# A selective-scan stage on one core: y summed on the other axis by fp32 transposes, and every second drive made by ScalarE and TensorE

## The chip, the cores and the metric

The kernel runs on one core of one Trainium2 chip. The metric is the device time of one execution in microseconds, lower is better. A core has five engines with queues of their own, which meet through semaphores: TensorE (PE in the rows, its weight loads PEld), VectorE (DVE), ScalarE (ACT), GpSimd (POOL) and SyncE (SP), which here only issues transfers.

## What is computed

The reference is a chain of small layers over x of 8 sequences x 128 tokens x 128 features. The part that matters is a state-space layer, run forwards and backwards:

```python
dt = softplus(einsum('blr,dr->bld', x_dbl[..., :8], Wdt) + bdt)
Bv, Cv = x_dbl[..., 8:40], x_dbl[..., 40:]          # 32 states
A = -exp(Alog)
def step(h, ins):                                    # 256 channels x 32 states
    dt_t, B_t, C_t, u_t = ins
    h = exp(dt_t[..., None] * A) * h + (dt_t * u_t)[..., None] * B_t[:, None, :]
    return h, einsum('bdn,bn->bd', h, C_t)
y = ys + uc * Dp
y = y * silu(z)
return einsum('bld,ed->ble', y, Wout)
```

Before it stands an expert layer, behind it a recurrent layer, an LSTM, and an attention and expert tail. The change touches the scan and what stands in its slots.

## The kernel before, in words

The scan works on a half of the batch (4 sequences, 512 tokens) and one direction at a time: four passes, of 32 steps each, one step for one state n. A step g (0 to 127) treats 256 channels as two halves h of 128 partitions, so its tensors are 128 x 1024 in fp32 (128 x 2 x 512). It has five parts:

- the decay exp(dt*A), by ScalarE in two instructions, written to a pair of PSUM banks, AB[g % 2];
- the drive dt*u*B, by GpSimd (`drive`), from dt*u and a row of B that a transfer has spread over the partitions (`Brow`);
- the recurrence, by VectorE in one scan instruction (`scan`), from the decay in PSUM and the drive in SBUF;
- the product of the state with C (`product`), in 23 of 32 steps by VectorE, with C spread into a PSUM bank by TensorE (`spread_c`), and in the 9 of list `lent` by GpSimd, with C from a transfer (`Crow`);
- the sum over states (`add_y`): TensorE multiplies the identity with the product and lets PSUM accumulate, a matmul of 512 columns for each h.

`dBu` (drive), `hst` (state) and `hC` (product) are rings of three. The rows call their parts mid and ring, p (a spent weight area) and ring, and hC.

Beside the steps stands side work. In slot m = g % 32 each engine also does one piece of the front of the next pass (convolution taps, z, dt, B and C) and of the back of the last one (gate, output projection, norm): `side_pe`, `side_act`, `side_pool`, `side_dve`. The front and back share PSUM bank XB, one piece after the other. The order on each engine is that in which the loops are written: in iteration g, TensorE does `spread_c(g-1)`, `add_y(g-2)` and the side piece; ScalarE `decay(g+1)` and the side piece; GpSimd `drive(g+2)`, `product(g)` if lent, and the side piece; VectorE `scan(g)`, `product(g-1)` if kept, and the side piece. A decay of step g waits for scan g-2, which frees its banks; a scan waits for both decays, its drive and the product of step g-3.

Of the kernel before, what the change touches and what calls it, by code (L numbers as in the profile page):

```python
# [58 lines left out]
def build(nc, pack0, pack1, conf, conb, rows, out):  # L59
    ctx = ExitStack()  # L60
    with ctx:
# [56 lines left out]
        class Router:  # L118
# [145 lines left out]

        k_yz, k_o, k_sq, k_cen, k_var, k_rstd, k_n, k_fuse, k_x1 = (
            sem("back_" + n) for n in ("yz", "o", "sq", "cen", "var", "rstd", "n", "fuse", "x1"))

# [21 lines left out]
        def side_pe(eng, m, cb, cf):  # L289
            X = turn_bank(cf, m)  # L290
            if cf is not None:
# [23 lines left out]
                elif m in (15, 17):  # L315
# [5 lines left out]
                    else:  # L321
                        eng.wait_ge(f_spv, 2 * cf + 2)
                    eng.matmul(X, w("WinzT_" + tag)[:, h * 128:(h + 1) * 128],
                               uin[d][:, th * HB:(th + 1) * HB, DC - 1:], start=True, stop=True).then_inc(f_zp, 1)
# [11 lines left out]
                elif m in (21, 22):  # L336
# [4 lines left out]
                               start=False, stop=True, skip_group_check=True).then_inc(f_sub, 1)  # L341
                elif m in (13, 14):
                    h = m - 13
                    if h == 0 or cf == 0:
                        eng.wait_ge(f_dtr, cf + 1)
                    else:
                        eng.wait_ge(f_spv, 2 * cf + 1)
                    eng.matmul(X, w("WdtP_" + tag)[0:BD, h * 128:(h + 1) * 128], dtr[:, :], start=True,
                               stop=True).then_inc(f_dtp, 1)
            if cb is not None:  # L350
                if m in (23, 24):
                    h = m - 23
                    if h == 0:
                        eng.wait_ge(k_yz, 2 * cb + 2)
                        eng.wait_ge(prep_pool, POOL_BACK)
# [6 lines left out]
                    mm = eng.matmul(X, WoC[:, cb % 2, h, :], yz[:, h, :], start=(h == 0), stop=(h == 1))  # L362
                    if h:
                        mm.then_inc(k_o, 1)
                elif m == 25:
                    eng.wait_ge(k_sq, cb + 1)
                    eng.wait_ge(k_cen, cb + 1)
                    eng.matmul(X, meanw, sq[:, :], start=True, stop=True).then_inc(k_var, 1)
                elif m in (29, 30) and cb % 2 == 1:
                    i = m - 29  # L370
                    if i == 0:
                        eng.wait_ge(k_rstd, 2 * cb + 1)
                    eng.wait_ge(k_n, cb + i)
                    mm = eng.matmul(X, WfG[:, i, :], lnout[i][:, :], start=(i == 0), stop=(i == 1))
                    if i:
                        mm.then_inc(k_fuse, 1)

        def side_act(eng, m, cb, cf):

            X = turn_bank(cf, m)  # L380
            if cf is not None:
# [27 lines left out]
                elif m in (21, 22):  # L409
                    eng.wait_ge(f_sub, 2 * cf + m - 20)  # L410
                    eng.activation(bc3[:, par, :], X[0:96, :], ACT.Copy).then_inc(f_part, 1)
                elif m in (13, 14):
# [25 lines left out]
            if cb is not None:  # L438
                if m == 24:
# [4 lines left out]
                elif m == 25:  # L444
# [3 lines left out]
                elif m == 26:  # L448
# [24 lines left out]
        def normalise(eng, m, cb):  # L473
            if m == 28:
# [50 lines left out]
        r0 = Router("r0")  # L525
# [3 lines left out]
        mG, mS = mid[:, 0:2, :], mid[:, 2:4, :]  # L529
# [331 lines left out]
        with nc.Block() as block:  # L861
# [29 lines left out]
            def _(eng):  # L891
# [29 lines left out]
                for g in range(ALL):  # L921
                    c, m = divmod(g, NS)
                    if g - 1 in kept:
                        spread_c(g - 1)
# [697 lines left out]
```

## Time and profile before

| | before |
|---|---|
| time, median of 3 runs | 830.12 us (829.1 to 830.42) |
| the profiled execution, its own time | 829.65 us |
| its span | 827.9 us |
| first scan starts, last scan starts | 89.3 us, 502.5 us |
| busy: PE, DVE, ACT, POOL | 668.0, 624.1, 353.0, 489.1 us |
| mean granted TensorE clock | 0.789 of full speed |

The scan stage is one half of the span. Everything ahead of it, and the recurrent layers and the tail behind it, stand unchanged in the diff. Busy shares of the whole span mix these stages, so the sections below read the scan stage alone.

### The profile page before, as it was taken

What the parts mean: (1) busy time and instruction counts of PE and PEld (TensorE: products, weight loads), DVE (VectorE), ACT (ScalarE), POOL (GpSimd) and SP (SyncE); (2) the same over time, 40 slices, a digit from 0 to 9 for tenths busy, and PEclk for the clock granted to TensorE, in tenths of its full rate; (3) what the DMA queues carried; (4) which work ended last, traced back from release to release, by engine and by line L of the source; (5) the groups of instructions that cost most, each with busy time, mean ns of one, the idle gap of its engine ahead of it and who ended that gap; (6) DMA issues with size and microseconds to landing.
All of it is one profiled execution on the core that took longest, in us unless ns stands there. A gap on an engine that the chain in (4) does not pass through costs nothing. (4 is left out here: it accounts for less than half of the span.)

```text
span 827.9 us, 12503 instructions
## 1 busy us (share of the span) xinstructions
PE 668.0 (81%) x4188; PEld 389.1 (47%) x4188; DVE 624.1 (75%) x1564; ACT 353.0 (43%) x855; POOL 489.1 (59%) x346
## 2 busy tenths in 40 slices
PE   7997688768888688888686787788899899998754
PEld 4332233223333233333222232777788888887643
DVE  3432799979999799998999995145667676676756
ACT  2426455834557445574344353233333333333221
POOL 0550899999999999999999991000113031130323
PEclk9999599999999999999999999555555555555555
DMA  9002233324333233432334320000000000000000
GB/s 366 21 0 70 88 115 108 102 74 126 107 120 102 63 120 115 118 102 62 123 100 127 101 69 0 1 2 2 2 2 6 2 5 5 2 4 2 5 5 6
DMA packets 26159, 52.81 MB, mean 64 GB/s; under 512 B 2928, under 2 KB 4080, under 8 KB 25712
## 3 DMA queue, kind: packets, MB, share of 16 engines
q1 hardware_dynamic: 26096, 52.02, 19.7%
q8 instruction: 33, 0.54, 0.3%
q14 instruction: 30, 0.25, 0.1%
HBM read 50.96 MB, written 1.05 MB: 63 GB/s over the span
## 5 line engine op out<-in xcount | busy, mean ns | idle before, releaser
L912 PE MATMUL PS<-hC,cf 128*128 128x512 f32 x512 | 257.0, 625 | 55.7 <-DVE hC L1008 29.6
L947 ACT ACTIVATE PS<-dt,Aneg 128x512 f32<-128x512 f32 x256 | 165.6, 681 | 139.1 <-DVE p L1018 91.7
L974 POOL TENSOR_TENSOR mid<-dtu,Brow 128x1024 f32<-128x1024 f32 x86 | 202.1, 2366 | 11.2 <-DVE dtu L468 11.2
L1018 DVE TENSOR_TENSOR_SCAN p<-PS,mid 128x1024 f32<-128x1024 f32 x86 | 195.6, 2281 | 13.0 <-issue 9.9
L912 PEld LDWEIGHTS PS<-hC,cf 128*128 128x128 f32 x512 | 96.2, 197 | 177.8 <-issue 82.3
L1425 PE MATMUL PS<-hp,Wh 128*128 128x8 f16 x2540 | 93.5, 170 | 31.6 <-DVE hp L1501 29.3
L1425 PEld LDWEIGHTS PS<-hp,Wh 128*128 128x128 bf16 x2540 | 84.9, 106 | 51.5 <-DVE hp L1501 47.4
L1018 DVE TENSOR_TENSOR_SCAN ring<-PS,ring 128x1024 f32<-128x1024 f32 x42 | 95.7, 2278 | 6.9 <-issue 5.3
L974 POOL TENSOR_TENSOR ring<-dtu,Brow 128x1024 f32<-128x1024 f32 x42 | 99.4, 2367 | 0.9 <-DVE ring L1018 0.9
L1460 ACT ACTIVATE gt<-PS 128x32 f32<-128x32 f32 x128 | 25.2, 197 | 128.4 <-PE PS L1425 126.9
L1329 POOL TENSOR_TENSOR tail_conv<-tail_conv,tail_pass 128x128 f32<-128x128 f32 x7 | 3.3, 465 | 125.8 <-DVE tail_pass L1294 125.8
L1381 PE MATMUL PS<-hr,p 128*128 128x8 f32 x254 | 73.3, 362 | 2.6 <-ACT hr L1467 2.5
L1008 DVE TENSOR_TENSOR hC<-p,PS 128x1024 f32<-128x1024 f32 x60 | 71.7, 1195 | 0.5 <-DVE p L1018 0.5
L1381 PEld LDWEIGHTS PS<-hr,p 128*128 128x128 f32 x254 | 63.9, 312 | 3.7 <-ACT hr L1467 3.5
L901 PE MATMUL PS<-bc,cb 96*128 96x512 bf16 x92 | 36.7, 399 | 35.1 <-DVE hC L1008 34.9
L1488 DVE SCALAR_TENSOR_TENSOR vv<-gt 128x16 f32<-128x16 f32 x128 | 22.5, 176 | 55.6 <-ACT gt L1460 54.0
L984 POOL TENSOR_TENSOR hC<-p,Crow 128x1024 f32<-128x1024 f32 x26 | 61.1, 2351 | 4.8 <-DVE p L1018 4.8
L1467 ACT ACTIVATE hr<-PS,p 128x8 f32<-128x8 f32 x128 | 34.2, 267 | 39.6 <-PE PS L1381 39.6
L901 PEld LDWEIGHTS PS<-bc,cb 96*128 96x128 bf16 x92 | 9.1, 99 | 83.4 <-DVE hC L1008 66.4
L1404 PE MATMUL PS<-x,WxLs 128*128 128x64 f32 x128 | 42.7, 438 | 0.0
L1311 POOL TENSOR_TENSOR tail_kvs<-tail_kv,dinv 128x128 f32<-128x128 f32 x7 | 3.5, 506 | 60.9 <-DVE tail_kv L1221 60.9
L1008 DVE TENSOR_TENSOR hC<-ring,PS 128x1024 f32<-128x1024 f32 x32 | 38.3, 1196 | 1.6 <-PE PS L901 1.6
(273 smaller groups left out, 971.5 us busy)
## 6 DMA issues: line engine op xcount, KB each, us to landing
Brow<-rows_bc SPq DMA_DIRECT2D x128, 256.0 KB, 3.2
Crow<-rows_bc SPq DMA_DIRECT2D x36, 256.0 KB, 3.3
p<-pack SPq DMA_DIRECT2D x1, 4133.0 KB, 17.2
cb<-conb SPq DMA_DIRECT2D x1, 1184.0 KB, 19.6
p<-pack SPq DMA_DIRECT2D x1, 1024.0 KB, 8.0
p<-pack SPq DMA_DIRECT2D x1, 528.5 KB, 3.9
rows_bc<-dtr SPq DMA_DIRECT2D x4, 128.0 KB, 2.4
y<-res SPq DMA_DIRECT2D x8, 64.0 KB, 1.6
```

What stands on the lines that cost most here:

```text
L901: eng.matmul(PS[:, CB, :], pick32[0:96, n * 128:(n + 1) * 128], bc3[:, c % 2, :], start=True, stop=True).then_inc(s_c, 1)
L912: eng.matmul(PS[:, YB[h], :], ident, hC[g % RING][:, h, :], start=(n == 0), stop=(n == NS - 1), skip_group_check=True).then_inc(s_y, 1)
L947: eng.activation(PS[:, AB[g % 2] + h, :], dt_[:, c % 2, h, :], ACT.Exp, scale=Aneg[:, c % 2, n + h * NS:n + h * NS + 1]).then_inc(s_da, 1)
L974: eng.tensor_tensor(dBu[g % RING], dtu[:, c % 2, :, :], Brow[:, g % 4, :].unsqueeze(1).to_broadcast([128, 2, HALF]), ALU.mult)\
L984: eng.tensor_tensor(hC[g % RING], hst[g % RING], Crow[:, j % 2, :].unsqueeze(1).to_broadcast([128, 2, HALF]), ALU.mult)\
L1008: eng.tensor_tensor(hC[g % RING], hst[g % RING], PS[:, CB, :].unsqueeze(1).to_broadcast([128, 2, HALF]), ALU.mult)\
L1018: eng.tensor_tensor_scan(flat(hst[g % RING]), flat(a), flat(dBu[g % RING]), 0.0, ALU.mult, ALU.add)\
L1381: eng.matmul(PS[:, RB[c % 2], s * B:(s + 1) * B], w("WhR"), hr[:, (t - 1) * B:t * B] if t else condT, start=False, stop=True, skip_group_c ...
L1404: eng.matmul(gates(c).rearrange("p (s g b) -> p s g b", g=G4, b=B)[:, :, g, :], WxLs[:, g * 128:(g + 1) * 128], x2[:, c * CHB:(c + 1) * CH ...
L1425: mm = eng.matmul(into(g), Wh3[:, i, g * 128:(g + 1) * 128], hp[:, (t - 1) % 2, part, :], start=False, stop=True, skip_group_check=True)
L1460: eng.activation(gt[:, t % 2, 0:G4, :], PS[:, LB[c % 2], s * G4 * B:(s + 1) * G4 * B] .rearrange("p (g b) -> p g b", b=B), ACT.Tanh, scale ...
L1467: eng.activation(hr[:, t * B:(t + 1) * B], PS[:, RB[c % 2], s * B:(s + 1) * B], ACT.Tanh, bias=w("bR")).then_inc(r_h, 1)
```

## The change

The sum y moves to the other axis. A product (channels on partitions) is cut into eight blocks of 128 x 128; each is the stationary operand of a matmul in transpose mode, with the identity as the moving one, and the eight accumulate in the same two banks with tokens on partitions. So z is computed with tokens on partitions as well, the skip term u*D becomes eight matmuls of 128 columns, and the gated y is transposed back by eight transposes and two copies (`back`) ahead of the output projection.

List `turned` holds every second step g, from g = 6. Its drive is made without GpSimd: dt*u is transposed once in a pass to `dtuT` (tokens on partitions, slots 27 and 28), as is B (`BT`, slot 12). Then ScalarE multiplies each of four sequences by its column of B (`scale_b`, four instructions of 128 x 256), and TensorE transposes the eight blocks back into the PSUM banks AB[g % 2] (`turn`). The decay of such a step goes to SBUF, into the ring `dBu`. The scan takes its operands the other way round.

`lent` grows from 9 to 17 of 32 steps. `Brow` has two buffers for four, `Crow` three for two. In cut form:

```diff
+                elif m in (27, 28):
+                    q = m - 27
+                    if q == 0:
+                        eng.wait_ge(f_dtu, cf + 1)
...
+                            mm = eng.transpose(X[:, at:at + 128],
+                                               dtu[:, cf % 2, h, (2 * q + b) * 128:(2 * q + b + 1) * 128], ident)
...
+                elif m in (27, 28):
+                    q = m - 27
+                    eng.wait_ge(f_dt_t, 2 * cf + q + 1)
+                    pos(eng, s_st, staged(cf))
+                    eng.activation(dtuT[:, 2 * q:2 * q + 2, :], X.rearrange("p (b i) -> p b i", i=DI), ACT.Copy)\
+                       .then_inc(f_dT, 1)
...
-        lent = [g for g in range(ALL) if g % NS in (1, 4, 7, 9, 12, 15, 17, 24, 30)]
+        lent = [g for g in range(ALL) if g % NS in (0, 2, 4, 5, 6, 8, 10, 12, 13, 14, 16, 18, 20, 21, 24, 28, 30)]
         kept = [g for g in range(ALL) if g not in lent]
+        turned = [g for g in range(6, ALL) if g % 2 == 0]
+        driven = [g for g in range(ALL) if g not in turned]
...
-                    for h in range(2):
-                        eng.matmul(PS[:, YB[h], :], ident, hC[g % RING][:, h, :], start=(n == 0), stop=(n == NS - 1),
-                                   skip_group_check=True).then_inc(s_y, 1)
...
+                    for q in range(2):
+                        for b in range(2):
+                            for h in range(2):
+                                at = b * DI + h * 128
+                                mm = eng.matmul(PS[:, YB[q], at:at + 128],
+                                                hC[g % RING][:, h, (2 * q + b) * 128:(2 * q + b + 1) * 128], ident,
+                                                start=(n == 0 and at == 0), stop=(n == NS - 1), is_transpose=True,
+                                                skip_group_check=True)
+                        mm.then_inc(s_y, 1)
...
+                def turn(g):
+
+                    j = turned.index(g)
+                    pos(eng, s_h, g - 1)
+                    for b in range(HB):
+                        eng.wait_ge(s_st, 2 * j + b // 2 + 1)
+                        for h in range(2):
+                            mm = eng.transpose(PS[:, AB[g % 2] + h, b * 128:(b + 1) * 128],
+                                               stage[(2 * j + b // 2) % 4][:, b % 2, h * 128:(h + 1) * 128], ident)
+                    mm.then_inc(s_tu, 1)
...
-                    pos(eng, s_h, g - 1)
-                    eng.activation(PS[:, AB[g % 2] + h, :], dt_[:, c % 2, h, :], ACT.Exp,
+                    pos(eng, s_h, g - 2 if g in turned else g - 1)
+                    eng.activation(dBu[g % RING][:, h, :] if g in turned else PS[:, AB[g % 2] + h, :],
...
+                    for b in range(HB):
+                        ac = eng.activation(stage[(2 * j + b // 2) % 4][:, b % 2, :], dtuT[:, b, :], ACT.Identity,
+                                            scale=BT[:, c % 2, b, n:n + 1])
...
+                    if g + 3 in turned:
+                        scale_b(g + 3)
...
-                    if g + 2 < ALL:
+                    if g + 2 in driven:
                         drive(g + 2)
```

What the diff does to the order is seen best in three places. TensorE in pass 0, slots 15 to 17 (L323 and L327 are z, L901 and L976 the spread of C, L912 and L990 the sum y). Before:

```order
L323 MATMUL PS<-uin_r,p 128x512
L912 MATMUL PS<-hC,cf 128x512 x2
L901 MATMUL PS<-bc,cb 128x512
L912 MATMUL PS<-hC,cf 128x512 x2
L323 MATMUL PS<-uin_r,p 128x512
```

In the changed kernel, at the same place:

```order
L327 MATMUL PS<-p,uin_r 128x256 x2
L976 MATMUL PS<-bc,cb 128x512
L990 MATMUL PS<-cf,hC 128x128 x8
L1012 MATMUL PS<-cf,p 128x128 x8
L990 MATMUL PS<-cf,hC 128x128 x8
L327 MATMUL PS<-p,uin_r 128x256 x2
```

Each pair of wide matmuls of L912 is now eight narrow ones with the product as stationary operand, and `turn` (L1012) puts eight more ahead of every second sum.

ScalarE in pass 0, slots 13 to 18 (L947 and L1045 are decays, the others but L1060 the front's dt and z). Before:

```order
L947 ACTIVATE PS<-dt,Aneg 128x512 x2
L416 ACTIVATE spl<-PS,p 128x512
L417 ACTIVATE spv<-PS,p 128x512
L947 ACTIVATE PS<-dt,Aneg 128x512 x2
L397 ACTIVATE th<-PS 128x512
L947 ACTIVATE PS<-dt,Aneg 128x512 x4
L397 ACTIVATE th<-PS 128x512
L421 ACTIVATE spe<-spl 128x512
```

In the changed kernel:

```order
L1045 ACTIVATE PS<-dt,Aneg 128x512 x2
L462 ACTIVATE spl<-PS,p 128x512
L463 ACTIVATE spv<-PS,p 128x512
L1045 ACTIVATE mid<-dt,Aneg 128x512 x2
L1060 ACTIVATE p<-dtuT,p 128x256 x4
L432 ACTIVATE th<-PS 128x512
L1045 ACTIVATE PS<-dt,Aneg 128x512 x2
L1045 ACTIVATE mid<-dt,Aneg 128x512 x2
L1060 ACTIVATE wrest<-dtuT,p 128x256 x2
L1060 ACTIVATE p<-dtuT,p 128x256 x2
L432 ACTIVATE th<-PS 128x512
L467 ACTIVATE spe<-spl 128x512
```

The four multiplications of `scale_b` (L1060) stand behind every second pair of decays, ahead of the side piece.

GpSimd in pass 0 around slots 21 to 25 (L974 and L1092 are drives, L984 and L1102 products, the others the front's dt and dt*u). Before:

```order
L974 TENSOR_TENSOR mid<-dtu,Brow 128x1024
L457 TENSOR_TENSOR spq<-spe,spq 128x1024
L974 TENSOR_TENSOR mid<-dtu,Brow 128x1024
L461 TENSOR_TENSOR spl<-spv,spl 128x1024
L974 TENSOR_TENSOR ring<-dtu,Brow 128x1024
L984 TENSOR_TENSOR hC<-p,Crow 128x1024
L465 TENSOR_TENSOR dt<-spl,spq 128x1024
L974 TENSOR_TENSOR mid<-dtu,Brow 128x1024
L468 TENSOR_TENSOR dtu<-uc,dt 128x1024
```

In the changed kernel:

```order
L1092 TENSOR_TENSOR ring<-dtu,Brow 128x1024
L1102 TENSOR_TENSOR hC<-p,Crow 128x1024
L507 TENSOR_TENSOR spq<-spe,spq 128x1024
L1092 TENSOR_TENSOR mid<-dtu,Brow 128x1024
L511 TENSOR_TENSOR spl<-spv,spl 128x1024
L1102 TENSOR_TENSOR hC<-p,Crow 128x1024
L515 TENSOR_TENSOR dt<-spl,spq 128x1024
L1092 TENSOR_TENSOR mid<-dtu,Brow 128x1024
L518 TENSOR_TENSOR dtu<-uc,dt 128x1024
```

Half of the drives have left the queue; what is left of this place is still a run of instructions with a product among them.

## Rows read from the trace of the kernel before

**Rows 1.** The page: tenths of busy time in 40 slices, and the granted clock.

```profile
PE   7997688768888688888686787788899899998754
DVE  3432799979999799998999995145667676676756
ACT  2426455834557445574344353233333333333221
POOL 0550899999999999999999991000113031130323
PEclk9999599999999999999999999555555555555555
```

**Rows 2.** Windows of passes 1 and 2: length, busy (instructions) by engine, clock, DMA, GB/s.

```profile
194.10:298.80 104.70, 84.84 (x196) 32.52 (x194) 99.85 (x63) 58.50 (x92) 104.30 (x47) 0.98 0.32 103
298.80:402.00 103.20, 86.40 (x195) 33.59 (x194) 97.82 (x61) 57.93 (x92) 103.14 (x47) 0.97 0.34 103
```

**Rows 3.** Timeline of VectorE and GpSimd in pass 2: start, length, instruction.

```profile
299.25 2.39 POOL L974 TENSOR_TENSOR ring<-dtu,Brow 128x1024 f32<-128x1024 f32 x1
300.96 1.20 DVE L1008 TENSOR_TENSOR hC<-p,PS 128x1024 f32<-128x1024 f32 x1
301.57 4.70 POOL L974 TENSOR_TENSOR mid<-dtu,Brow 128x1024 f32<-128x1024 f32 x2
302.07 2.28 DVE L1018 TENSOR_TENSOR_SCAN ring<-PS,ring 128x1024 f32<-128x1024 f32 x1
304.27 1.19 DVE L1008 TENSOR_TENSOR hC<-p,PS 128x1024 f32<-128x1024 f32 x1
351.20 0.66 DVE L500 SCALAR_TENSOR_TENSOR sz<-th,PS 128x512 f32<-128x512 f32 x1
351.78 2.28 DVE L1018 TENSOR_TENSOR_SCAN p<-PS,mid 128x1024 f32<-128x1024 f32 x1
```

**Rows 4.** Timeline and groups of ScalarE: decays, side pieces, narrower instructions.

```profile
254.14 1.30 ACT L947 ACTIVATE PS<-dt,Aneg 128x512 f32<-128x512 f32 x2
255.38 1.32 ACT L429 ACTIVATE spq<-spe,eps 128x512 f32<-128x512 f32 x2
L947 ACT ACTIVATE PS<-dt,Aneg 128x512 f32<-128x512 f32 x256 | 165.6, 681 | 139.1 <-DVE p L1018 91.7 <-DVE ring L1018 43.8 <-DVE dt L470 3.3
L1196 ACT ACTIVATE tail_tg<-PS 128x256 f32<-128x256 f32 x8 | 3.1, 382 | 6.0 <-PE PS L1150 6.0
L715 ACT ACTIVATE dscale<-cf,ldec 128x128 f32<-128x128 f32 x1 | 0.4, 401 | 0.0
```

**Rows 5.** ScalarE's waits in passes 1 and 2: total us, times, longest.

```profile
ACT th L390 <- PE PS L311: 9.8, 4, 2.7
ACT spl L416 <- PE PS L348: 6.7, 4, 2.7
ACT th L397 <- PE PS L323: 5.9, 4, 2.8
ACT th L442 <- PE PS L362: 5.7, 2, 2.8
```

**Rows 6.** Timeline of TensorE: the sum y, fp32 weight loads, and transposes of bf16.

```profile
269.99 1.88 PE L912 MATMUL PS<-hC,cf 128*128 128x512 f32 x4
22.42 0.62 PE L204 MATMUL PS<-cb,r_parts 128*24 128x128 bf16 x8
29.94 0.53 PEld L662 LDWEIGHTS PS<-p 128*128 128x128 f32 x4
533.79 1.83 PEld L1417 LDWEIGHTS PS<-H,WhLs 128*128 128x128 f32 x8
```

**Rows 7.** Windows with two levels of the clock, columns as in rows 2.

```profile
80.00:100.00 20.00, 10.32 (x13) 3.64 (x14) 15.04 (x10) 11.19 (x17) 13.11 (x6) 0.50 0.21 71
360.00:400.00 40.00, 33.56 (x75) 13.04 (x74) 34.91 (x22) 22.10 (x37) 39.94 (x19) 0.92 0.31 93
600.00:700.00 100.00, 92.26 (x1214) 84.56 (x1212) 68.98 (x452) 35.12 (x166) 16.87 (x36) 0.50 0.01 3
```

**Rows 8.** Timeline of the two ends of the scan stage.

```profile
86.89 4.65 POOL L974 TENSOR_TENSOR mid<-dtu,Brow 128x1024 f32<-128x1024 f32 x2 [11.22 <-DVE dtu L468]
89.34 4.59 DVE L1018 TENSOR_TENSOR_SCAN p<-PS,mid 128x1024 f32<-128x1024 f32 x2 [2.39 <-POOL mid L974]
502.55 2.28 DVE L1018 TENSOR_TENSOR_SCAN p<-PS,mid 128x1024 f32<-128x1024 f32 x1
```

## What the change was forecast to do

> **What bounds the kernel now.** I read the busy tenths of the page first [rows 1]. From the fifth slice to the twenty-fourth GpSimd stands at 8 or 9 tenths and VectorE at 7 to 9; ahead of that and behind it other engines carry the work, and the diff leaves those parts alone. So the question is what a pass of 32 steps costs. The windows of passes 1 and 2 [rows 2] answer it: of 104.7 and 103.2 us GpSimd is busy 104.3 and 103.14. It has no gap. VectorE follows with 99.9 and 97.8, TensorE with 84.8 and 86.4, ScalarE with 58. The reader is to see two engines close together: GpSimd is the bound by about 5 us a pass, so taking its load away alone would give only that; the rest must come from VectorE.
>
> The timeline gives the pace of one instruction behind another [rows 3]. A GpSimd product or drive of 128x1024 starts 2.32 us after the one before (299.25 to 301.57; the length shown, 2.39, overlaps). A scan takes 2.20 (302.07 to 304.27), a VectorE product 1.11 (300.96 to 302.07), a side piece of z 0.58 (351.20 to 351.78). Check on a pass before: GpSimd has 32 drives, 9 products and 4 side pieces, 45 x 2.32 = 104.4, which is the window. VectorE has 32 x 2.20 + 23 x 1.11 + about 4.1 of side pieces = 100.0.
>
> **The change, part by part.**
>
> GpSimd in passes 1 to 3 loses 16 drives and gains 8 products: 16 + 17 + 4 = 37 instructions, 85.8 us, and about 1.4 for the small ones, so 87.2 a pass.
>
> VectorE loses 8 products: 100.0 - 8 x 1.11 = 91.1 a pass. The scan reads one operand from PSUM and one from SBUF as before, only in exchanged places; I cost that at nothing.
>
> ScalarE gains four multiplications in 16 steps. No row shows 128x256 with a pointer scale. From below, the 382 ns of an instruction of 128x256 without one; from above, the 401 ns of 128x128 with one and 107 more for 128 further columns, 508 [rows 4]. Decays of 681 ns follow each other at 0.62 (254.14 to 255.38 is two), so consecutive ones overlap by 0.06; half the width takes off 0.21 and gives 0.40 each. That is 64 x 0.40 = 25.7 us a pass. With the copies of slots 12, 23, 24, 27 and 28 (2.6 us), ScalarE stands at 57.9 + 25.7 + 2.6 = 86.2 a pass, below VectorE, but it is a queue. In slots 13 to 22 it has 20 decays (12.3), five times `scale_b` (8.0) and 17 side instructions and a table load (11.7), 32.0 us, where VectorE needs ten steps of 2.85, 28.5. I charge 3.5 us there in three passes.
>
> TensorE loses the wide matmuls of L912: 128 in a pass at 0.43 ((1.88 - 0.59) / 3 [rows 6]), 55 us, and 8 spreads of C of about 0.4, so 86.4 becomes 28. It gains, a pass, 256 transposes for the sum, 128 for `turn` and 16 at the sides: 400. No row shows an fp32 transpose. Below: bf16 transposes follow each other at 0.057 ((0.62 - 0.22) / 7). Then a single fp32 weight load at 0.113 ((0.53 - 0.19) / 3). Above: an fp32 matmul here is two records of each kind, so two loads, 0.226; and at the half clock one load takes 0.214 ((1.83 - 0.33) / 7), two 0.43 [rows 6]. I take 0.113: 28 + 45 = 73 us a pass, with room under 91. TensorE becomes the bound beyond (91 - 28) / 400 = 0.158 each, and the gain is gone at (103.3 - 28) / 400 = 0.188.
>
> The Trainium skill (TensorE: Matmul & The Clock Gate, Terms) gives transpose mode as four times faster for fp32. By it a transpose would be a quarter of the 0.213 that 128 columns cost in two passes, 0.053 as an estimate, and TensorE would stand at 49 us; the sum is VectorE's either way.
>
> The hand-over of the bank. A turned step's drive goes to the banks that scan g-2 has just left, and scan g needs it one scan and mostly one product later, 2.20 + 1.11 = 3.3 us. Eight transposes at 0.113 and a start of 0.3 take 1.2, covered. Without that cover (at 0.43 each, 3.7 us) every second step would lose 0.4 us and more. Queued behind `turn` are the sum y and the side piece, for which ScalarE waits.
>
> GpSimd's load is uneven. In slots 4 to 6 it does product, drive, product, product, 9.3 us, and then drive 9, in the time in which VectorE can do four scans and one product; counting forward, scan g = 9 starts 0.6 us late. Slots 12 to 14 and 20 to 21 are like it. In slots 20 to 25 it has 10 instructions, 23.2 us, against about 17 of VectorE, and drive 27 comes 1.5 us late. I charge 3 us for three passes. In pass 0 steps 2 and 4 are still driven: up to product 6 it has 12 instructions from 86.89 on, to 114.7, when VectorE stands at scan 9 as well; drive 9 makes that 3 us. ScalarE's run overlaps with these in slots 12 to 22, so I take 16 of 3 x 3.5 + 3 x 3 = 19.5, and 3 for pass 0.
>
> The transfers: drives have two rows in place of four, products three in place of two. A driven step comes every 5.7 us, and a row lands in about 3 us; nothing is exposed.
>
> The ends. At the start, decay 0 now stands behind two copies of dt*u (slots 27 and 28 of the front of pass 0), each behind four transposes, at the half clock [rows 7]: dt*u is ready at 86.8, two times (0.9 transposes and latency + 0.6 copy) = 3.0, two decays 1.3, so first scan at about 91.6 in place of 89.34 [rows 8], +2.3. At the end, y goes back by two rounds of four transposes and a copy ahead of the projection: two times about 1.3, +2.7.
>
> **The sum.** The stage now runs from 89.34 to 502.55 + 2.28 [rows 8], 415.5 us. Then: 4 x 91.1 = 364.4, + 3 + 16 = 383.4, a stage shorter by 32.1. With + 2.3 + 2.7 the execution is 27.1 shorter: 829.65 - 27.1 = 802.6. The profiled execution lies 0.5 under the median of the runs, so **803 us**. By itself this case spans 790 (only a third of the runs of work is exposed, and the ends cost less) to 818 (all of them, and small waits between).
>
> **The rivals.**
>
> *TensorE's clock falls, and TensorE becomes the bound: slower.* For it: between 600 and 700 us TensorE is busy 92% with narrow matmuls, and the granted clock is 0.50, which is 1.2 GHz; between 80 and 100, half busy, the same; between 360 and 400, with wide matmuls at 84%, 0.92 of 2.4 GHz [rows 7]. After the change most of its instructions are narrow. Against: 128 columns are not the 8 of that tail. The price at the half clock: other work 28 x 2 = 56, transposes 400 x 0.214 = 86, together 142 a pass, 568 in four, so 829.65 + 568 - 415.5 = 982 at the worst; in half of each pass only, (91 + 142) / 2 x 4 = 466 and 19 for the rest, 899. With transposes at twice the bf16 pace, 0.114, it would be 56 + 46 = 102 a pass, near 835. It decides where TensorE passes 103 us a pass. The Trainium skill says the like (TensorE: Matmul & The Clock Gate, Part 4): transpose mode does not count as activity for the clock. By that rule the clock would fall in slots 23 to 31 at least. The trace has no fp32 transposes to show it. Chance 15%.
>
> *Two passes for each transpose at full clock: slower.* 28 + 400 x 0.226 = 118 a pass, 474, so 888 us. Chance 5%.
>
> *ScalarE keeps its waits: no gain.* It is a queue, and in passes 1 and 2 it waited for TensorE's side pieces: 28.1 us in the four rows shown, nearly 38 with the smaller ones, 19 a pass [rows 5]. Before, this was free, as decays had 139 us of idle time to give [rows 4]. Now 86.2 + 19 = 105 a pass in three passes, and 91 in the last, 406, with the 3 of pass 0 and 5 for the ends: 829.65 - 415.5 + 414 = 828. Against: a wait shrinks by as much as ScalarE comes later, and the side pieces of TensorE come sooner if the sum y costs 0.9 in place of 1.7 us. In part it gives 815 to 828. Chance 15%.
>
> *The forecast*, 790 to 818: 62%. The remaining 3% lie below it: faster pieces than I count, 780 to 790.
>
> **Numbers.** A measurement of this kernel tells about 0.2% (1.7 us) from no change. Faster: the forecast and what lies below it, 65%, and 7 of 15 for ScalarE's waits in part: 72%. The same: 5%, from the same rival. Slower: 23%, the clock, the two passes and 3 of 15. The range, 790 to 850, leaves out the 3% below and most of the clock and two-pass cases, about 17%; it takes in the bound of the narrow transposes at the half clock.
>
> **What would show it.** GpSimd at 84 to 90 us a pass and VectorE over 92% busy in the middle passes; L1060 at 0.45 to 0.51 us each; L990 following each other at about 0.11 and one record for each; scans of turned steps at 2.28 us still. The forecast is wrong if the scans wait for PE (L1012) or ACT (L1045), if the window of a pass exceeds 97 us, or if the clock of passes 1 to 3 is near 0.5 and TensorE is over 90% busy there.

## The result, and the profile after

| | before | after |
|---|---|---|
| time, median | 830.22 us (829.1 to 830.42, 4 runs) | 801.71 us (800.52 to 804.05, 4 runs) |
| ratio | | 0.9663, 95% interval 0.9639 to 0.9686 |
| span of the profiled execution | 827.9 us | 798.7 us |
| first scan starts, last scan ends | 89.34, 504.83 us | 92.21, 468.97 us |
| the stage between them | 415.5 us | 376.8 us |
| last scan's end to the first LSTM instruction (memset of `gt`) | 14.3 us | 20.8 us |

The change makes the kernel 28.5 us faster, where 27 were forecast. The page of the kernel after, tenths of busy time and the granted clock, answers to [rows 1]:

```profile
PE   7998488678787888878676866988989999898764
DVE  3422689999998999989999961345667667676756
ACT  2524679978899988998677823233333333333211
POOL 0550599998999989999799740000203113030322
PEclk9999699999998999989889985555555555555555
```

The stage now ends in the twenty-fourth slice, VectorE has the nines, and ScalarE has risen from mostly 4 or 5 tenths to mostly 7 to 9. The clock stays at 8 or 9 tenths inside the stage. The windows of passes 1, 2 and 3 after, each from the first scan of the pass to the first of the next, columns as in [rows 2]:

```profile
187.90:283.00 95.10, 77.68 (x483) 56.97 (x482) 91.11 (x55) 85.64 (x161) 87.27 (x40) 0.95 0.30 93
283.00:379.07 96.07, 79.20 (x492) 57.29 (x491) 92.09 (x55) 86.50 (x163) 88.66 (x40) 0.96 0.28 93
379.07:468.98 89.91, 63.80 (x419) 51.39 (x417) 88.17 (x50) 65.50 (x124) 76.82 (x34) 0.90 0.27 85
```

The order of the columns is TensorE, its weight loads, VectorE, ScalarE, GpSimd. Passes 1 and 2 cost 95.1 and 96.1 us in place of 104.7 and 106.4. (The second window of [rows 2] ends at 402.0, one scan before pass 3 begins at 405.20, so its 103.2 us are 31 steps; from 298.78 to 405.20 GpSimd is busy 106.36 of 106.42.) VectorE is busy 96% of them. The third line is pass 3, which has no front to prepare: 89.9 us. Pass 0, from 92.21 to 187.90, takes 95.7.

The new instructions, from the groups of their lines (least, median and longest in ns, first and last start):

```profile
L1060 ACT ACTIVATE p<-dtuT,p x184: 492/496/510, 100.1 to 457.9; 128x256 f32<-128x256 f32 x184
L1045 ACT ACTIVATE PS<-dt,Aneg x134: 667/678/696, 90.9 to 464.1; 128x512 f32<-128x512 f32 x134
L1045 ACT ACTIVATE mid<-dt,Aneg x82: 705/709/722, 106.8 to 460.7; 128x512 f32<-128x512 f32 x82
L990 PE MATMUL PS<-cf,hC x1024: 270/273/477, 98.2 to 471.7; 128*128 128x128 f32 x171
```

1024 matmul records for 128 steps of eight blocks: one record for each fp32 transpose. What a transpose costs behind another is read from a run of eight in the timeline of TensorE (start, length, instruction). In the first row the granted clock is 1.00 (window 466.82 to 467.90), in the second 0.50 (98.24 to 100.18):

```profile
466.82 1.09 PE L990 MATMUL PS<-cf,hC 128*128 128x128 f32 x8 [3.06 <-DVE hC L1126]
98.24 1.94 PE L990 MATMUL PS<-cf,hC 128*128 128x128 f32 x8 [4.77 <-POOL hC L1102]
```

One record alone takes 0.27 us, and 0.48 at the half clock (median and longest of the group above). So a transpose behind another costs (1.09 - 0.27) / 7 = 0.117 us at full clock and (1.94 - 0.48) / 7 = 0.21 at half.

The waits of the scans (total us, times), all passes together:

```profile
  ACT PS L1045: 14.0, 11
  issue: 3.9, 7
  POOL mid L1092: 1.3, 2
  ACT mid L1045: 1.0, 3
```

Of ScalarE's 14.0 us, 4.7 are the start of the stage. The rest sits in few places, which the timeline of VectorE shows. In pass 1 (passes 0 and 2 have the same three within 0.02):

```profile
249.67 2.29 DVE L1137 TENSOR_TENSOR_SCAN ring<-PS,ring 128x1024 f32<-128x1024 f32 x1 [1.18 <-ACT PS L1045]
255.90 2.29 DVE L1137 TENSOR_TENSOR_SCAN p<-PS,mid 128x1024 f32<-128x1024 f32 x1 [1.59 <-ACT PS L1045]
268.68 2.29 DVE L1137 TENSOR_TENSOR_SCAN ring<-PS,ring 128x1024 f32<-128x1024 f32 x1 [0.57 <-issue]
```

These are slots 21, 23 and 27. With 0.2 at slots 9 and 16 and 0.16 at slot 15 they make 3.9 us, and 91.1 + 3.9 is the pass. ScalarE's timeline ahead of the first of them:

```profile
241.12 0.63 ACT L467 ACTIVATE spe<-spl 128x512 f32<-128x512 f32 x1
241.77 1.28 ACT L470 ACT_TABLE_LOAD   x1
243.07 1.33 ACT L1045 ACTIVATE mid<-dt,Aneg 128x512 f32<-128x512 f32 x2
244.31 1.69 ACT L1060 ACTIVATE p<-dtuT,p 128x256 f32<-128x256 f32 x4
245.90 1.32 ACT L475 ACTIVATE spq<-spe,eps 128x512 f32<-128x512 f32 x2
247.13 1.32 ACT L478 ACTIVATE spq<-spq,eps 128x512 f32<-128x512 f32 x2
248.36 1.28 ACT L1045 ACTIVATE PS<-dt,Aneg 128x512 f32<-128x512 f32 x2
```

No row has idle time in brackets: ScalarE is not waiting, it is late. The decay for scan 21 stands behind four multiplications, four instructions of the front's dt and, ahead of them, a table load of 1.28 us, which is as long as the scan's wait; no run moves it. In all, the stage is VectorE's work (in the four passes 89.4 + 91.1 + 92.1 + 88.2 = 360.7) and about 16 us of waits of the scans inside it.

### The profile page after: what moved, and what is told of

It is laid out like the page before. It is cut to its first block and busy times, and to the rows that moved or that the text cites. A ratio compares the mean times of both kernels' runs of the same rounds, so it can differ in the third digit from the quotient of the medians.

```text
span 798.7 us, 14922 instructions
## 1 busy us (share of the span) xinstructions
PE 638.1 (80%) x5300; PEld 486.6 (61%) x5300; DVE 589.2 (74%) x1532; ACT 457.3 (57%) x1119; POOL 424.7 (53%) x317
## 5 line engine op out<-in xcount | busy, mean ns | idle before, releaser
L990 PE MATMUL PS<-cf,hC 128*128 128x128 f32 x1024 | 148.6, 293 | 26.8 <-POOL hC L1102 18.7
L990 PEld LDWEIGHTS PS<-cf,hC 128*128 128x128 f32 x1024 | 125.0, 151 | 62.2 <-POOL hC L1102 30.2
L1102 POOL TENSOR_TENSOR hC<-p,Crow 128x1024 f32<-128x1024 f32 x46 | 108.6, 2363 | 23.2 <-DVE p L1137 23.2
L1137 DVE TENSOR_TENSOR_SCAN p<-PS,mid 128x1024 f32<-128x1024 f32 x45 | 102.7, 2284 | 14.7 <-ACT PS L1045 11.1
L1092 POOL TENSOR_TENSOR mid<-dtu,Brow 128x1024 f32<-128x1024 f32 x45 | 106.2, 2362 | 11.0 <-DVE dtu L518 11.0
L1045 ACT ACTIVATE PS<-dt,Aneg 128x512 f32<-128x512 f32 x134 | 86.8, 681 | 28.8 <-DVE p L1137 19.3
L1137 DVE TENSOR_TENSOR_SCAN p<-mid,PS 128x1024 f32<-128x1024 f32 x41 | 93.0, 2269 | 0.6 <-ACT mid L1045 0.4
L1060 ACT ACTIVATE p<-dtuT,p 128x256 f32<-128x256 f32 x184 | 79.4, 497 | 0.0
L1012 PE MATMUL PS<-cf,p 128*128 128x128 f32 x368 | 55.6, 291 | 18.5 <-DVE p L1137 12.3
L1012 PEld LDWEIGHTS PS<-cf,p 128*128 128x128 f32 x368 | 44.5, 150 | 28.3 <-DVE p L1137 17.8
L1102 POOL TENSOR_TENSOR hC<-ring,Crow 128x1024 f32<-128x1024 f32 x22 | 52.1, 2369 | 8.6 <-DVE ring L1137 8.6
L1045 ACT ACTIVATE mid<-dt,Aneg 128x512 f32<-128x512 f32 x82 | 54.3, 710 | 0.0
L1092 POOL TENSOR_TENSOR ring<-dtu,Brow 128x1024 f32<-128x1024 f32 x22 | 52.0, 2365 | 2.2 <-DMA Brow<-rows_bc 1.3
```

Of the source, the lines that this page charges most:

```text
L990: mm = eng.matmul(PS[:, YB[q], at:at + 128], hC[g % RING][:, h, (2 * q + b) * 128:(2 * q + b + 1) * 128], ident, start=(n == 0 and at == 0 ...
L1012: mm = eng.transpose(PS[:, AB[g % 2] + h, b * 128:(b + 1) * 128], stage[(2 * j + b // 2) % 4][:, b % 2, h * 128:(h + 1) * 128], ident)
L1045: eng.activation(dBu[g % RING][:, h, :] if g in turned else PS[:, AB[g % 2] + h, :], dt_[:, c % 2, h, :], ACT.Exp, scale=Aneg[:, c % 2, n ...
L1060: ac = eng.activation(stage[(2 * j + b // 2) % 4][:, b % 2, :], dtuT[:, b, :], ACT.Identity, scale=BT[:, c % 2, b, n:n + 1])
L1092: eng.tensor_tensor(dBu[g % RING], dtu[:, c % 2, :, :], Brow[:, i % BROWS, :].unsqueeze(1).to_broadcast([128, 2, HALF]), ALU.mult)\
L1102: eng.tensor_tensor(hC[g % RING], hst[g % RING], Crow[:, j % CROWS, :].unsqueeze(1).to_broadcast([128, 2, HALF]), ALU.mult)\
```

## The experiments

Every kernel below is the changed one with one edit, unless it says otherwise; ratios are to the kernel before, on the same chip.

**One part alone.** Three kernels do parts of the change. `y_only` has the sum by transposes, with the old list and every drive on GpSimd. It also goes back to four rows of B and two of C, and leaves out the transposes and copies of slots 12, 27 and 28, which only the turned drives need:

```diff
-                elif m in (27, 28):
+                elif m in (127, 128):
...
-        BROWS, CROWS = 2, 3
+        BROWS, CROWS = 4, 2
...
-        lent = [g for g in range(ALL) if g % NS in (0, 2, 4, 5, 6, 8, 10, 12, 13, 14, 16, 18, 20, 21, 24, 28, 30)]
+        lent = [g for g in range(ALL) if g % NS in (1, 4, 7, 9, 12, 15, 17, 24, 30)]
...
-        turned = [g for g in range(6, ALL) if g % 2 == 0]
+        turned = []
```

> Only the sum y (with z, the skip term and the way back of y) is moved to the other axis; drives and the list lent are those of the kernel before, with four B rows and two C rows. Theory (VectorE and GpSimd set the stage, TensorE has room): the stage stays at 415 us, the longer way from the last product to the projection adds 3 to 7, so 832 to 837 us. Rival (the shorter sum on TensorE is itself part of the gain, because ScalarE waits less for side pieces): under 825.

Measured: 835.92 us (834.92 to 836.82), ratio 1.0084 (1.0067 to 1.0101). The stage takes 415.7 us, as before; the end is 5.6 us longer. A window of 40 us in it:

```profile
160.00:200.00 40.00, 27.48 (x121) 21.05 (x120) 35.53 (x22) 16.75 (x26) 39.94 (x20) 0.65 0.31 94
```

GpSimd has no gap, so the shorter sum on TensorE is worth nothing by itself. Nor is TensorE less busy here: 27.5 us of 40, where the kernel before had 27.9; the granted clock is 0.65 in place of 0.96.

`turned_only` has the turned drives too, with the old list of nine products:

```diff
-        lent = [g for g in range(ALL) if g % NS in (0, 2, 4, 5, 6, 8, 10, 12, 13, 14, 16, 18, 20, 21, 24, 28, 30)]
+        lent = [g for g in range(ALL) if g % NS in (1, 4, 7, 9, 12, 15, 17, 24, 30)]
```

> As changed, but lent is the old list of 9 steps, so VectorE keeps 23 products a pass. Theory: GpSimd falls to 29 instructions of 2.32 us, 68 a pass, and VectorE's 100.0 a pass is the bound: stage 400 + about 9, ends + 9.5, so 833 us, no gain, with GpSimd under 75% busy. Rival (taking drives off GpSimd is the gain): under 812.

Measured: 822.84 us (822.65 to 824.46), ratio 0.9929 (0.9913 to 0.9946). The stage runs from 92.45 to 492.19, 399.7 us or 99.9 a pass on average; VectorE is busy 395.2 of it, and 100.0 a pass is what its work was counted at before. The time is 10 us under the 833 that I expected and 11 over the rival's 812. The stalls that I allowed for mostly did not come: the scans wait 4.0 us inside the stage. GpSimd is busy 28 us of 40:

```profile
160.00:200.00 40.00, 27.38 (x190) 22.12 (x188) 39.43 (x25) 32.12 (x61) 28.23 (x13) 0.96 0.24 66
```

`lent_only` has the new list and the sum by transposes, with every drive on GpSimd (`turned = []`).

> As changed, but no step is turned: GpSimd makes all 32 drives and 17 products of a pass (four B rows, three C rows). Theory: 53 instructions of 2.32 us and 1.4, 124 a pass in three passes and 115 in the last, 488 in place of 415, so about 905 us with GpSimd at 99%. Rival (GpSimd's load was not the bound, its run of work hides): under 850.

Measured: 903.11 us (898.7 to 904.44), ratio 1.0896 (1.0878 to 1.0914), a stage of 481.7 us; the scans wait 92 us for GpSimd, and it is busy 459.8 of 460 (100.00 to 560.00). This kernel has four rows of B and three of C. What follows from the three: the parts don't add. The sum alone is +6.6 us, the turned drives with their two rows of B then give 13.1 (VectorE bounds at 100 a pass), and only behind them do the eight further products give 21 more; without the turned drives the same list costs 67.

**Transposes or plain matmuls.** `y_matmul` sums the blocks by ordinary fp32 matmuls with the same operands.

```diff
-                                                start=(n == 0 and at == 0), stop=(n == NS - 1), is_transpose=True,
+                                                start=(n == 0 and at == 0), stop=(n == NS - 1),
```

> As changed, but the eight blocks of the sum y are plain fp32 matmuls with the identity, not in transpose mode; the result is the same. Theory: two records each in place of one, following each other at 0.107, so 0.213 a block for 0.117; TensorE stands at 28 + 256 x 0.213 + 144 x 0.117 = 99 us a pass and passes VectorE's 91: stage 400 to 415, 825 to 842 us. Rival (two loads and columns overlap, or TensorE still has room): within 5 us of 802.

Measured: 816.65 us (816.23 to 817.95), ratio 0.9852 (0.9835 to 0.9868), stage 392.0 us. The sum of one step, in the timeline of its TensorE:

```profile
243.19 1.95 PE L990 MATMUL PS<-cf,hC 128*128 128x128 f32 x16
```

Sixteen records, two for each block: (1.95 - 0.27) / 15 = 0.112 each, 0.224 a block, where a transposed block costs 0.117. For 256 blocks a pass that is 27 us more, which brings TensorE to 95% of the stage:

```profile
100.00:480.00 380.00, 362.63 (x2783) 320.18 (x2783) 350.53 (x201) 311.97 (x590) 332.06 (x147) 1.00 0.28 90
```

The direction was expected and the size was smaller: TensorE comes within reach of VectorE and not past it. The scans' waits rise from 20 to 30 us (27 of them for decays), VectorE's other instructions wait 4 us more, and a pass becomes 3.8 us longer on average. This is the test of the term p, the cost of one transpose behind another: at 0.117 the room is there, at 0.224 it is nearly gone.

**The changed kernel again, and ScalarE's run.** `after_again` is the changed kernel unedited, run beside `acts_spread`, `scale_half` and `warm_end`.

> The changed kernel itself, run beside the others of this call: 801 to 803 us. All theories agree.

Measured: 802.17 us (799.31 to 809.28), ratio 0.9677 (0.9646 to 0.9708). The longest of its six executions had a mean granted clock of 0.685, the others 0.757 to 0.766. The changed kernel's times spread more than the old one's, so a difference of 1 or 2 us between kernels below rests on their traces.

`acts_spread` takes ScalarE's four instructions of slot 19 apart: two in slot 19, two in slot 20, and the logarithms of slots 20 and 21 in 21 and 22.

```diff
-            if cf is not None and m == 19:
-                for h in range(2):
...
+            if cf is not None and m in (19, 20):
+                h = m - 19
...
-            if cf is not None and m in (20, 21):
-                h = m - 20
+            if cf is not None and m in (21, 22):
+                h = m - 21
```

> As changed, but ScalarE's piece of slot 19 (four instructions of 0.62 us) is cut in two, half in slot 19 and half in 20, and the two logarithms move from slots 20, 21 to 21, 22. Theory (the 15 us for which scans wait for ScalarE come from its run of work in slots 13 to 22): less by 2 to 6 us, 796 to 800. Rival (total work of ScalarE in the ten slots decides, not its place): within 1.5 us of the changed kernel.

Measured: 801.82 us (801.49 to 804.96), ratio 0.967 (0.9657 to 0.9682): no gain. The wait of 1.18 us at slot 21 became 0.82 at slot 22; 1.59 at slot 23 stayed and 0.57 at slot 27 became 0.7. The rival held: ScalarE's queue is full from slot 19 to slot 23, and moving a piece inside this stretch moves the wait.

`scale_half` multiplies 128 of the 256 columns in `scale_b`, and so leaves out half of each turned drive.

```diff
-                        ac = eng.activation(stage[(2 * j + b // 2) % 4][:, b % 2, :], dtuT[:, b, :], ACT.Identity,
+                        ac = eng.activation(stage[(2 * j + b // 2) % 4][:, b % 2, 0:128], dtuT[:, b, 0:128], ACT.Identity,
```

> As changed, but each of the 244 multiplications of scale_b treats 128 of its 256 columns; the rest of the staged drive keeps old values, so this leaves out half of that work. It takes 244 x 0.107 = 26 us from ScalarE and nothing from the others. Theory (ScalarE is what keeps the stage 12 us above VectorE's 364): scans no longer wait for ScalarE, the stage falls to 365 to 369, 790 to 795 us. Rival (GpSimd's uneven load holds it): 798 to 802 us.

Measured: 802.21 us (800.91 to 802.32), ratio 0.9664 (0.9651 to 0.9676): no gain, and my theory that ScalarE's amount of work alone holds the stage above VectorE's floor fell. The multiplications did shorten (496 to 389 ns) and ScalarE's waits did shrink: slot 21 from 1.18 to 0.22, slot 23 from 1.59 to 1.16. But slot 27 took it back:

```profile
270.08 2.29 DVE L1137 TENSOR_TENSOR_SCAN ring<-PS,ring 128x1024 f32<-128x1024 f32 x1 [1.77 <-ACT mid L1045]
```

The bracket names a decay. But the decays of step 27 are over at 267.99. GpSimd's timeline of the same kernel shows the cause: it works without a gap from slot 20 on, and the drive of slot 27 is the third row, over at 269.99, just ahead of the scan at 270.08:

```profile
262.98 2.36 POOL L1102 TENSOR_TENSOR hC<-ring,Crow 128x1024 f32<-128x1024 f32 x1
265.30 2.37 POOL L515 TENSOR_TENSOR dt<-spl,spq 128x1024 f32<-128x1024 f32 x1
267.62 2.37 POOL L1092 TENSOR_TENSOR ring<-dtu,Brow 128x1024 f32<-128x1024 f32 x1
```

A wait for several semaphores is put down to one of them, so the label was not the cause.

**The second limit, GpSimd's run.** `lent_moved` lets GpSimd take the product of slot 26 in place of slot 21's.

```diff
-        lent = [g for g in range(ALL) if g % NS in (0, 2, 4, 5, 6, 8, 10, 12, 13, 14, 16, 18, 20, 21, 24, 28, 30)]
+        lent = [g for g in range(ALL) if g % NS in (0, 2, 4, 5, 6, 8, 10, 12, 13, 14, 16, 18, 20, 24, 26, 28, 30)]
```

> One product of GpSimd per pass moves from slot 21 to slot 26, the count stays 17. Theory (GpSimd's run of slots 20 to 27 is the second limit, behind ScalarE's late decays of slots 21 and 23): VectorE's wait at slot 27, 0.57 to 0.59 us in each of passes 0 to 2, goes to under 0.1, the waits at slots 21 (1.18) and 23 (1.59) stay, and the time is 1.7 us below the changed kernel's 801.7 to 802.2: 800.3, with 799.0 to 801.5 for it. Rival (the stall at slot 27 comes from a late decay, as its label of "issue" or ScalarE would allow): the stall stays and the time is 801.5 to 803. A second rival: the product that VectorE now has at slot 21 delays the scans there and moves the wait rather than removing it; then the stall of slot 23 grows by about 0.6 and the time is the same.

Measured: 804.46 us (801.2 to 806.55), ratio 0.9682 (0.9658 to 0.9706). A miss: pass 1 takes 95.7 us in place of 95.1, and the execution is no faster. The wait at slot 23, which was to stay, falls from 1.59 to 0.48. GpSimd now has a gap of 2.44 us ahead of product 24, and still the wait at slot 27 is 0.58; and product 26 stands ahead of drive 29, which makes a new wait of 1.6 at slot 29. Rows of its timeline, GpSimd and then VectorE:

```profile
264.55 2.38 POOL L1102 TENSOR_TENSOR hC<-ring,Crow 128x1024 f32<-128x1024 f32 x1 [2.44 <-DVE ring L1137]
266.88 2.36 POOL L515 TENSOR_TENSOR dt<-spl,spq 128x1024 f32<-128x1024 f32 x1
269.19 2.37 POOL L1092 TENSOR_TENSOR ring<-dtu,Brow 128x1024 f32<-128x1024 f32 x1
271.65 2.29 DVE L1137 TENSOR_TENSOR_SCAN ring<-PS,ring 128x1024 f32<-128x1024 f32 x1 [0.58 <-issue]
278.84 2.29 DVE L1137 TENSOR_TENSOR_SCAN p<-PS,mid 128x1024 f32<-128x1024 f32 x1 [1.61 <-POOL mid L1092]
```

So here it is not the whole run of slots 20 to 27 that holds scan 27, but a chain that begins with scan 24: product 24, dt, drive 27, 2.33 us each, 7.0 us, in which VectorE has 6.6 us of work (from 264.47, where scan 24 ends, to 271.07). In the changed kernel too product 24 starts only when scan 24 is over (a gap of 0.17 us ahead of it); in `scale_half`, with no gap there, the run itself adds 1.2 us.

`half_moved` is that list with the halved multiplications, which leave out half of each turned drive.

> The moved product together with the halved multiplications (scale_b on 128 of 256 columns, half of the staged drive is left out). Halving alone gave 802.2 us: the waits at slots 21 and 23 fell by 0.96 and 0.43 a pass and the one at slot 27 rose by 1.2. Theory (two limits in series, ScalarE first and GpSimd's run behind it): with both eased the three passes lose 1.39 + 0.57 = 2.0 us each, and the time is 802 - 6 = 796, with 794.5 to 798 for it. Rival (something else, a floor of VectorE or TensorE itself, holds the stage at 376 to 378 us): 800 to 803, with new waits in other slots. If only the run matters: 800.3.

Measured: 799.5 us (797.74 to 800.24), ratio 0.963 (0.9617 to 0.9644). In between: the wait at slot 23 is gone, slot 21 is 0.22 and slot 27 falls from 1.77 to 0.57, but slot 29 costs 1.6 here too. `scale_half` and `lent_moved` alone gave nothing, the two together 2.7 us against `scale_half`. That speaks for two limits, one behind the other; the list was the wrong cure for the second.

`moved_warm` is the moved list with the matmuls of `warm_end` (below).

> The moved product with the extra wide matmuls at the end of the last pass (that kernel measured 798.46). If the two gains add, 798.5 - 1.7 = 796.8, with 795.8 to 798.0 for it. If the move brings nothing, 798 to 799.5. This is the candidate for a kernel faster than both.

Measured: 799.97 us (799.1 to 801.46), ratio 0.9643 (0.9629 to 0.9656). The median is 1.5 us above `warm_end` alone (798.46). The two intervals overlap, but the trace has the wait of 1.6 at slot 29 again, and pass 1 takes 95.7 us in place of 95.1.

**The end of the stage.** After the last scan the execution takes 20.8 us where it took 14.3, and 2.7 more were forecast. The timeline of the output projection, before (L362):

```profile
509.97 1.98 PE L362 MATMUL PS<-yz,WoC 128*128 128x512 f32 x4 [1.38 <-DVE yz L1025]
```

And after (L398), with the transposes and copies ahead of it (L391, L488):

```profile
473.31 0.66 PE L391 MATMUL PS<-cf,yz 128*128 128x128 f32 x4 [1.38 <-DVE yz L1143]
474.00 0.60 ACT L488 ACTIVATE back<-PS 128x512 f32<-128x512 f32 x1 [9.19 <-PE PS L391]
475.91 0.60 ACT L488 ACTIVATE back<-PS 128x512 f32<-128x512 f32 x1
476.56 3.78 PE L398 MATMUL PS<-back,WoC 128*128 128x512 f32 x4 [0.97 <-ACT back L488]
```

The window of that place after, columns as in [rows 2]:

```profile
473.00:489.60 16.60, 11.21 (x18) 3.76 (x18) 2.08 (x3) 6.16 (x8) 0.00 (x0) 0.59 0.00 0
```

The two rounds of transposes and copies put 3.3 us between the gate and the projection. The first takes 1.3, as forecast, the second 1.9: its transposes run at a falling clock, and its copy stands behind a table load of ScalarE that is over at 475.90, 0.3 us after the transposes. The same four matmuls then take 3.78 us in place of 1.98: the granted clock is 0.50 while they run and 0.59 in the whole window (half of 2.4 GHz is 1.2), where it was 1.00 in the same place before. From the projection's start to the LSTM it is 13.2 us against 9.2. `warm_end` tests that part: nine extra fp32 matmuls of 512 columns, whose results nobody reads, in the last steps and among the transposes.

```diff
+                        if g >= ALL - 3:
+                            eng.wait_ge(k_rstd, 2 * (PASSES - 2) + 1)
+                            for i in range(2):
+                                eng.matmul(PS[:, XB, :], ident, uc[:, 1, 0, :], start=True, stop=True)
                         add_y(g - 2)
...
+                    if m in (23, 24, 25):
+                        eng.matmul(PS[:, AB[0], :], ident, uc[:, 1, 0, :], start=True, stop=True)
                     side_pe(eng, m, PASSES - 1, None)
```

> As changed, with nine fp32 matmuls of 512 columns added on TensorE, whose results nobody reads: two ahead of the sum in each of the last three steps, one ahead of each of the last slots 23, 24 and 25. Theory (of the 6.5 us that the way from the last scan to the recurrent stage grew, about 4 are the clock at its lower level during the projection, mean and fusion): granted clock near 1.0 there, 797 to 799.5 us. Rival (the added matmuls cost as much as they give, or the clock falls all the same): 801 to 805 us.

Measured: 798.46 us (798.1 to 799.51), ratio 0.9627 (0.9615 to 0.9639), 3.7 us under `after_again`. Its projection in the timeline:

```profile
478.01 1.99 PE L398 MATMUL PS<-back,WoC 128*128 128x512 f32 x4 [0.39 <-ACT back L488]
```

And its window from the gate to the end of the tail's first part:

```profile
474.40:487.00 12.60, 8.19 (x22) 2.95 (x22) 2.13 (x3) 6.16 (x8) 0.00 (x0) 1.00 0.00 0
```

The clock is 1.00 and the projection is back at 1.99 us: more work for TensorE makes the kernel faster here. The two rounds still cost 3.3, since the second copy now waits 0.6 us for the table load.

**Both cures together.** `drive_first` has the change's own list and the matmuls of `warm_end`; GpSimd issues drive 27 behind product 24, ahead of the sum that makes dt.

```diff
-                    if g + 2 in driven:
+                    if g + 2 in driven and m != 25:
                         drive(g + 2)
                     if g in lent:
                         product(g)
+                    if m == 24:
+                        drive(g + 3)
                     side_pool(eng, m, *neighbours(c))
```

> The list is the change's own again; only GpSimd's drive of slot 27 is issued ahead of the sum that makes dt in slot 24, with the extra wide matmuls at the end. In the traces VectorE's wait at slot 27 (0.57 us) has behind scan 24 a chain of three GpSimd instructions of 2.33 us: product 24, dt, drive 27, while VectorE has 6.4 us of work in the same stretch. Theory: with dt behind the drive the chain is 4.7 us, the wait at slot 27 is under 0.1 in passes 0 to 2, the waits at slots 21 (1.18) and 23 (1.59) stay, period of a pass 94.5 us (95.1 before the edit), and the time 798.5 - 1.7 = 796.8, with 795.5 to 798.0 for it. Rival (the wait moves once more: dt and dt*u now end later and hold drive 29, as the moved product did): a wait of 0.5 to 1.5 us at slot 29 and 798 to 800.

Measured: median 797.44 us of five executions (796.08 to 798.53), ratio 0.9607 (0.9595 to 0.962); a sixth execution took 2036.85 us, for a reason that nothing recorded shows, and is in neither number. GpSimd and VectorE in pass 1:

```profile
262.54 2.38 POOL L1108 TENSOR_TENSOR hC<-ring,Crow 128x1024 f32<-128x1024 f32 x1
264.88 2.36 POOL L1098 TENSOR_TENSOR ring<-dtu,Brow 128x1024 f32<-128x1024 f32 x1
267.19 2.37 POOL L515 TENSOR_TENSOR dt<-spl,spq 128x1024 f32<-128x1024 f32 x1
268.98 2.28 DVE L1145 TENSOR_TENSOR_SCAN ring<-PS,ring 128x1024 f32<-128x1024 f32 x1
275.60 2.29 DVE L1145 TENSOR_TENSOR_SCAN p<-PS,mid 128x1024 f32<-128x1024 f32 x1
```

Scans 27 and 29 (the last two rows) wait for nothing in passes 0 and 1; in pass 2 scan 27 still waits 0.28, by its label for a decay. Slots 21 and 23 keep their 1.18 and 1.59, and pass 1 takes 94.43 us, where 94.5 was expected. The rival's new wait did not come. The chain scan 24, product, dt, drive was the cause of the wait at slot 27. This kernel has the lowest median of all; against `warm_end` the gain is 1.0 us where 1.7 were expected, and the two intervals overlap, so the evidence for the step is the trace rather than the time.

## Why the prediction was right

**The two bounds of before.** GpSimd and VectorE a few us apart, so that both had to lose work: `turned_only` stops at 99.9 a pass, with VectorE busy 99% of the stage, and `lent_only` shows the price of GpSimd's load left in place. Right, and the order in which the parts pay is the strongest evidence for it. One reading was off: the 103.2 us of [rows 2] hold 31 steps, and pass 2 took 106.4. The sum did not use it, as it measured the stage from its two ends.

**VectorE at 91.1 a pass.** Passes 1 and 2 have 91.1 and 92.1. The exchanged operands of the scan cost nothing (2.26 to 2.29 us). The factor of four was too coarse: pass 0 has 89.4 and pass 3, which prepares no next pass, 88.2. The sum is 360.7 in place of 364.4.

**GpSimd 87.2, ScalarE 86.2.** Measured 87.3 and 88.7 for GpSimd, 85.6 and 86.5 for ScalarE, in passes 1 and 2. The multiplication with a pointer scale took 496 ns, inside the bounds of 382 and 508, and follows at 0.40.

**TensorE 73 a pass, p = 0.113.** A transpose costs 0.117 and TensorE is busy 78 to 79 us in passes 1 and 2. `y_matmul` confirms that the change stood on this number: at 0.224 a block for the sum alone 14.5 us of the 28 are gone. The Trainium skill (TensorE: Matmul & The Clock Gate, Terms) has transpose mode at four times the speed for fp32; the runs show 1.9 times (0.224 against 0.117).

**The slot runs, 3 + 16 us.** The waits inside the stage sum to 15.7, so the size was nearly right, and the places were partly right: slots 21 and 23 behind ScalarE's queue and slot 27 behind GpSimd. In passes 1 and 2 ScalarE's part is 3.1 a pass for the 3.5 of the sum; the other two waits, slots 9 and 27, are 0.8 for the 3 that GpSimd's uneven load was charged with. What I had wrong is their nature. I took the overlap of the two engines as a small correction, yet they stand one behind the other: `acts_spread`, `scale_half` and `lent_moved` each turned at one engine and gained nothing, because the other, or a later slot of the same one, took the time back. Nor had I seen that scan 27 hangs on a chain from scan 24 rather than on the length of the run.

**The ends.** The start is +2.9 for +2.3. The end is +6.4 for "two rounds of four transposes and a copy ahead of the projection: two times about 1.3, +2.7": this term of the sum was mis-sized. The two rounds cost 3.3, the gate comes 0.8 earlier behind the last scan, and 4.0 are the half clock, which I had weighed for the stage and not for the tail right behind it. Stage and ends together: 376.8 instead of 383.4 is 6.6 less, 4.3 of it are given back at the ends, and so the total came within 1.3 us. The profiled execution took 800.52 us, 2.1 under the 802.6 of the sum. Two errors of opposite sign have helped, and that the number came so close is luck; that the gain came from VectorE and GpSimd is not.

**The rivals.** TensorE's clock: in the stage of the profiled execution it did not fall far, 0.90 to 0.96 by pass. The fall in slots 23 to 31 that was named with this rival came in part: in pass 1 it is 0.88 from 255.90 to 283.00 and 0.98 ahead of that, with short stretches at 0.50. For the last 17 us the rival came true, and one execution of `after_again`, of which no trace was kept, had a lower mean clock (0.685) and took 809.28 us. In the profiled execution no scan waits for TensorE. Two passes for a transpose: out, one record for each. ScalarE keeps its waits: out, they were mostly absorbed, and what is left is a queue that is full, with no idle time in it from slot 19 to slot 23. In passes 1 and 2 its waits for TensorE's front and back pieces (L425, L462, L492, L497) are 12.1 us against 28.1 in [rows 5]. One sign of being wrong did show, scans that wait for ScalarE's decays (L1045); it was drawn too sharply, since the sum itself charged such waits.

## What to carry to other kernels

When two engines stand a few per cent apart, moving work pays only in the order in which it frees both, so test each part alone and expect the parts not to add. A wait's label names one of several semaphores: before curing it, look for the engine without gaps that ends just ahead of the waiting instruction, then for the chain behind that; often the order of two instructions is enough. And cost the stretch right behind a changed stage too, since TensorE's clock there depends on what TensorE did last.

## What the runs showed of the hardware

The sum by transposes lowered the granted clock where little else ran on TensorE. The scan stage of five kernels, one window each (columns as before). The kernel before:

```profile
100.00:500.00 400.00, 317.53 (x718) 121.83 (x717) 381.39 (x231) 210.89 (x331) 395.72 (x176) 0.97 0.33 102
```

`y_only`:

```profile
100.00:500.00 400.00, 268.25 (x1287) 189.44 (x1286) 380.75 (x231) 213.22 (x336) 395.51 (x176) 0.78 0.33 102
```

`lent_only`:

```profile
100.00:560.00 460.00, 288.61 (x1242) 205.30 (x1241) 348.77 (x197) 210.77 (x332) 459.82 (x204) 0.71 0.34 107
```

The changed kernel:

```profile
100.00:460.00 360.00, 282.17 (x1770) 211.46 (x1769) 344.00 (x197) 309.59 (x586) 327.39 (x145) 0.94 0.30 95
```

`turned_only`:

```profile
100.00:480.00 380.00, 284.30 (x1792) 217.89 (x1790) 375.43 (x229) 309.02 (x583) 256.84 (x114) 0.93 0.22 68
```

`y_only` and `lent_only` have the fewest transposes of the last four and the lowest clock (0.78, 0.71). With 128 more transposes a pass it rises to 0.94 and 0.93, and with the sum as plain matmuls (`y_matmul`) it is 1.00. The Trainium skill (TensorE: Matmul & The Clock Gate, Part 4) says that the full clock does not engage for transpose mode, which does not count as busy in the same way. `y_only`, `lent_only` and the end of the stage would fit it, the last two kernels don't: more transposes went with a higher clock, and the run of eight at 466.82 has 1.00. What the clock follows here stays open: TensorE was also busy for less of the time where the clock is low (67% and 63% of the window, against 78% and 75%), and no run separates the number of transposes from that or from how evenly TensorE is fed.

The other two points: the decay's activation of 128x512 takes 709 ns where it writes to SBUF and 678 where it writes to PSUM, and an fp32 matmul of 128 columns is paid for in records, 0.112 us each, so that its two records cost about twice one transpose.
